# Latent attention in a four-stage transformer kernel: order of the first head, banks, output buffers, and where row statistics are taken

**Profile.** One profiled execution on the slowest core, in us unless ns is written; L12 is line 12 of the kernel. 1 busy time (PEld: TensorE's weight loads), 2 busy tenths in 40 slices (PEclk: granted clock), 3 DMA queues, 4 the chain that ended last, 5 costly groups with the idle time before them and its releaser, 6 DMA issues.

```text
span 2736.4 us, 32350 instructions
## 1 busy us (share of the span) xinstructions
PE 2497.5 (91%) x12000; PEld 1862.2 (68%) x12004; DVE 1470.3 (54%) x2807; ACT 1338.6 (49%) x2219; POOL 277.2 (10%) x217
## 2 busy tenths in 40 slices
PE   3699999999956678888999999999999999999999
PEld 2355555655533455556888888888888888888887
DVE  5555555545388656664565555444444444444444
ACT  2355555545357454444655444444444444444444
POOL 4111010100023244430000000000000000000000
PEclk9699999999978789999999999999999999999999
DMA  2000000000010000002000000000000000000000
GB/s 89 0 1 1 1 1 1 1 1 1 1 32 1 18 18 2 2 1 51 8 12 12 12 12 12 12 12 12 12 12 12 12 12 16 13 12 1 9 24 31
DMA packets 48288, 33.94 MB, mean 12 GB/s; under 512 B 22736, under 2 KB 43652, under 8 KB 48004
## 3 DMA queue, kind: packets, MB, share of 16 engines
q1 hardware_dynamic: 48132, 31.87, 4.1%
HBM read 27.26 MB, written 4.19 MB: 11 GB/s over the span
## 4 chain that ended last, share of the span: by engine, by line
PE 53%; DVE 0%; DMA 0%; ACT 0%; issue 0%; DVEq 0%
PE psum L2266 26%; PE psum L2281 18%; PE psum L2283 9%; PE psum L2241 0%; PE psum L1020 0%; DMA first<-in_L_ffn_W_dram 0%; PE psum L2249 0%; ACT WS L2169 0%; DVE X L2107 0%; DVE X L2113 0%; DVE ZE L1010 0%; DVE zT_lo L2045 0%; ACT zT_hi L2174 0%; DVE WS L2032 0%; ACT hF L2201 0%; ACT GT L2180 0%
## 5 line engine op out<-in xcount | busy, mean ns | idle before, releaser
L2281 PE MATMUL psum<-WS,hS_hi 128*128 128x512 f32 x2048 | 748.8, 399 | 0.0
L2201 ACT ACTIVATE hF<-psum,b 128x512 f32<-128x512 f32 x512 | 352.8, 689 | 727.8 <-PE psum L2266 727.7
L2083 DVE TENSOR_TENSOR hS_lo<-hF,hS_hi 128x512 fp32r<-128x512 f32 x512 | 348.4, 690 | 665.6 <-ACT hS_hi L2204 665.1
L2266 PE MATMUL psum<-zT_hi,WS 128*128 128x512 f32 x2048 | 643.2, 395 | 2.5 <-DVE zT_lo L2045 2.5
L2283 PE MATMUL psum<-WS,hS_lo 128*128 128x256 f32 x2048 | 573.0, 280 | 0.0
L2281 PEld LDWEIGHTS psum<-WS,hS_hi 128*128 128x128 f32 x2048 | 384.3, 188 | 99.8 <-DVE X L2113 10.1
L2283 PEld LDWEIGHTS psum<-WS,hS_lo 128*128 128x128 f32 x2048 | 386.1, 189 | 21.3
L2266 PEld LDWEIGHTS psum<-zT_hi,WS 128*128 128x128 f32 x2048 | 349.2, 188 | 70.4 <-issue 2.8
L2204 ACT ACTIVATE hS_hi<-psum,b 128x512 fp32r<-128x512 f32 x512 | 349.1, 682 | 0.0
L2266 PE MATMUL psum<-zT_lo,WS 128*128 128x512 f32 x1024 | 319.9, 393 | 0.0
L888 PE MATMUL psum<-PR,V 128*65 128x512 f32 (+1 forms) x576 | 295.0, 593 | 0.0
(11 more groups left out here) (331 smaller groups left out, 2985.1 us busy)
## 6 DMA issues: line engine op xcount, KB each, us to landing
first<-in_L_ffn_W_dram SPq DMA_DIRECT2D x64, 256.0 KB, 2.7
X<-in_x_dram SPq DMA_DIRECT2D x4, 1024.0 KB, 11.5
out_dram<-X SPq DMA_DIRECT2D x8, 512.0 KB, 2.9
QB<-RW SPq DMA_DIRECT2D x128, 0.5 KB, 1.7
b<-in_L_ffn_b_dram SPq DMA_DIRECT2D x1, 1024.0 KB, 5.8
H<-in_L_ffn_w_down_dram SPq DMA_DIRECT2D x1, 704.0 KB, 6.6
H<-in_L_ffn_w_gate_dram SPq DMA_DIRECT2D x1, 640.0 KB, 4.3
H<-in_L_ffn_w_up_dram SPq DMA_DIRECT2D x1, 640.0 KB, 5.5
```

Of the source, the lines that this page charges most:

```text
L2083: dve.tensor_tensor(hS["lo"][:, m % NH, :], hF[:, m % 2, :], f32(hS["hi"][:, m % NH, :]), ALU.subtract).then_inc(s["hs"], 1)
L2201: act.activation(hF[:, m % 2, :], bank[4 + m % 2][:], ACT.Gelu_apprx_tanh, bias=bias)
L2266: i = pe.matmul(bank[4 + m % 2][:], w1(x, e % 2, kk, f), zT[y][:, kk, c * CH:(c + 1) * CH], start=j == 0, stop=j == 5)
L2281: pe.matmul(bank[t].rearrange("p (x d) -> p x d", x=2), hS["hi"][:, m % NH, t * P:(t + 1) * P], w2_both(e % 2, f), start=f == 0, stop=False)
```

**Old kernel.**

| what | us |
|---|---|
| median time | 2741.07 |
| the profiled execution, its time | 2738.09 |
| its span | 2736.4 |
| TensorE matmul busy | 2497.5 (91%) |
| VectorE busy | 1470.3 (54%) |
| ScalarE busy | 1338.6 (49%) |
| GpSimd busy | 277.2 (10%) |
| granted TensorE clock, 80 to 120 us | 0.50 |
| granted TensorE clock, 250 to 700 us | 1.00 |
| TensorE busy in 20 to 40 us | 0.0 of 20 |
| TensorE busy in 80 to 120 us | 17.3 of 40 |
| TensorE busy in 250 to 700 us | 430.7 of 450 |
| last small transfer of the quantised FFN, behind its weights, landed | 764.75 |

**Reference program.**

```python
x = x + _L0_xattn_ref(ctx_768, _layernorm(x), mask, ...)   # latent attention: 4 heads of 64, queries from x,
                                                           # keys and values from 77 context rows and the 1024 rows of x
x = x + _L0_ffn_ref(_layernorm(x), ...)                    # FFN with x, weights and hidden values rounded to 8 bits
x = x + _L1_xattn_ref(_layernorm(x), ctx_768, ...)         # 16 heads of 16 over the context
x = x + _L1_ffn_ref(_layernorm(x), ...)                    # 8 experts, every one on all rows, gated
```

**Modification.** The setup keeps the statistics and roots of batch 0 alone. Those of batches 1, 2 and 3, and batches 0 and 1 of the quantised FFN's, are taken inside the latent attention. Head 0's chunks are turned in the order 0, 3, 1, 4, 2, the first two beside the last projections, into five banks of PSUM; its coarse scores alternate between banks 0 and 1 and banks 2 and 3, and its context scores use bank 6. The bias addition of batch 0 on GpSimd waits for the first row of maxima. The last four output pairs alternate between two buffers, and each is turned before the one ahead of it is projected. The chains of counting semaphores (`Link`) go on from block to block.

```diff
@@ setup
-            for b in range(B):
-                pool.wait_ge(s_var, b + 2)
-                ...  (roots of batch b)
+            pool.wait_ge(s_var, 2)
+            x_roots(k, pool, link, 0)
-            dve.wait_ge(s_x, B * 16)
-            for b in range(B):
-                x_stats(k, dve, link, s_var, b)
+            dve.wait_ge(s_x, 16)
+            x_stats(k, dve, link, s_var, 0)
@@ latent_attention
+    FIRST = (0, 3, 1, 4, 2)
+    def head_bank(v, c):
+        return bank[(6, 7)[c % 2] if v else (0, 2, 5, 1, 3)[c]]
+    def coarse_bank(v, t):
+        return 0 if v else 2 * (t % 2)
+    def context_bank(v):
+        return bank[3 if v else 6]
+    def out_parts(r):
+        return lnS if r >= 4 * B - 4 and r % 2 == 0 else OS
@@ GpSimd
+            def first_roots(b):
+                pool.wait_ge(s["stat"], b)
+                x_roots(k, pool, link, b)
+                pool.sem_inc(s["rs"], 1)
+            first_roots(1)
             for b in range(B):
                 for j in range(NK):
                     inverse_norm(b * NK + j)
+                if b == 0:
+                    pool.wait_ge(s["rk"], 1)
                 add_bias(b)
+                if b and b + 1 < B:
+                    first_roots(b + 1)
+            for b in range(B - 2):
+                ...  (inverse root of batches 0 and 1 for the quantised FFN)
@@ VectorE
                 split_ln(p)
+                if p == 0:
+                    dve.wait_ge(k.s_x, (B - 1) * 16)
+                    x_stats(k, dve, link, s["stat"], 1)
...
-            for c in range(5):
+            for c in FIRST[:2]:
                 low_turned(0, c)
-            for r in range(2):
-                context_max(0, r)
+            for n in tiles_of(NP - 2):
+                normalise(n)
+            mean_squares(NK - 1)
+            for c in FIRST[2:4]:
+                low_turned(0, c)
+            normalise(NK - 1)
             for t in range(TB):
                 coarse_max(0, t)
+                if t == 0:
+                    low_turned(0, FIRST[4])
+                if t in (1, 2):
+                    context_max(0, t - 1)
...
                     if st == 13:
                         norm_out(2 * u)
+                    if st == 14 and u % H0 == H0 - 1:
+                        x_stats(k, dve, link, s["stat"], (2, 3, 0, 1)[u // H0])
@@ ScalarE
                 keep_v(p)
+                if p == NP - 2:
+                    for c in FIRST[:2]:
+                        high_turned(0, c)
-            for c in range(5):
+            for c in FIRST[2:]:
                 high_turned(0, c)
@@ TensorE (its projections take in FIRST[:2] in the same way)
-                if n:
+                if v:
                     pe.wait_ge(s["cd"], n)
+                elif t >= 2:
+                    pe.wait_ge(s["cd"], t - 1)
...
             turn_out(last)
             turn_sums(2 * NU - 1)
+            turn_out(last + 1)
             project_out(last)
-            turn_out(last + 1)
+            turn_out(last + 2)
             project_out(last + 1)
-            turn_out(last + 2)
+            turn_out(last + 3)
             project_out(last + 2)
-            turn_out(last + 3)
             project_out(last + 3)
@@ quantised_ffn, VectorE
-            for b in range(B):
+            for b in range(2, B):
                 x_stats(k, dve, link, s["stat"], b)
```

More of the change, by code:

```diff
@@ L75, in __init__ @@
         self.bank = [self.psum[:, i, :] for i in range(8)]
+        self.s_link = {n: self.sem(f"s_{n}") for n in ("dve", "pool")}
+        self.links = {}
     def sb(self, name, shape, dt=F32, ctx=None):
@@ L84, in sb_twice, with link @@
         return early_one, self.sb(*second, ctx)
+    def link(self, eng, name):
+        last = self.links.get(name)
+        self.links[name] = Link(eng, self.s_link[name], last.base + last.n if last else 0)
+        return self.links[name]
     def sem(self, name):
         return self.ctx.enter_context(self.nc.semaphore(name))
-def take_wait(k, act, n):
-    act.wait_ge(k.s_taken, n + 1)
-    act.activation(k.taken[:], k.ones[0:1, 0:1], ACT.Copy).then_inc(k.s_taken, 1)
 def f32(ap):
@@ L151, in setup @@
     k.ones = k.sb("ones", [P, P])
-    k.taken = k.sb("taken", [1, 1])
     k.mhalf = k.sb("mhalf", [P, 72])
@@ L202, in setup @@
     s_small = k.sem("s_small")
-    s_x = k.sem("s_x")
+    s_x = k.sem("s_x0")
+    k.s_x = k.sem("s_x")
     s_ident = k.sem("s_ident")
@@ L207, in setup @@
     s_lo = k.sem("s_lo")
-    s_dve = k.sem("s_dve0")
-    s_pool = k.sem("s_pool0")
     s_var = k.sem("s_var0")
@@ L222, in _ @@
             for b in range(B):
-                sp.dma_start(k.X[:, b * TB:(b + 1) * TB, :], xv[:, b * TB:(b + 1) * TB, :]).then_inc(s_x, 16)
+                sp.dma_start(k.X[:, b * TB:(b + 1) * TB, :], xv[:, b * TB:(b + 1) * TB, :]).then_inc(k.s_x if b else s_x, 16)
             for i, name in enumerate(("L0_xattn_ln_l_g", "L0_xattn_ln_l_b")):
@@ L242, in _ @@
         def _(pool):
-            link = Link(pool, s_pool)
+            link = k.link(pool, "pool")
             link(pool.memset(k.ident[:], 0.0))
@@ L253, in _ @@
             inverse_root(pool, link, k.crstd[0:C, :], k.cvar[0:C, :], k.mhalf[0:C, 0:B])
-            mh = k.mhalf[:, 0:TB]
-            for b in range(B):
-                pool.wait_ge(s_var, b + 2)
[L257 to L262, removed]
+            pool.wait_ge(s_var, 2)
+            x_roots(k, pool, link, 0)
         @block.scalar
@@ L282, in _ @@
         def _(dve):
-            link = Link(dve, s_dve)
+            link = k.link(dve, "dve")
             dve.wait_ge(s_w, 5 * 16)
@@ L336, in latent_attention @@
     names = ("z zt lnf ls pj pv qk vk ssr rn qn tc th tl cc cm cs cd mn rt rk rd sc ex av ou ot on o2 oh ol yo xa bo "
-             "dve init").split()
+             " stat rs").split()
     s = {n: k.sem(f"a_{n}") for n in names}
@@ L347, in latent_attention, with place @@
     TURNS = {1: 0, 2: 1, 3: 2, 4: 3, 5: 4}
+    FIRST = (0, 3, 1, 4, 2)
     COARSE = {7: 0, 8: 1, 9: 2, 11: 3, 12: 4, 13: 5, 15: 6, 16: 7}
+    def place(v, c):
+        return 5 * v + (c if v else FIRST.index(c)) + 1
+    def head_bank(v, c):
[6 more added lines that the diff above has]
+        return lnS if r >= 4 * B - 4 and r % 2 == 0 else OS
     def off(kt):
@@ L399, in _ @@
         def _(pool):
[L400 to L404, removed]
+            link = k.link(pool, "pool")
+            link(pool.memset(f32(KA[:, :, C:KOFF]), 0.0))
+            link(pool.memset(f32(KB[E0:E0 + 1, :, :]), 1.0))
+            link(pool.memset(V[:, :, :, :, E0:E0 + 1], 1.0))
+            pool.sem_inc(s["rs"], 1)
             def inverse_norm(n):
@@ L422, in _ @@
                     inverse_norm(b * NK + j)
+                if b == 0:
+                    pool.wait_ge(s["rk"], 1)
                 add_bias(b)
+                if b and b + 1 < B:
+                    first_roots(b + 1)
+            for b in range(B - 2):
+                pool.wait_ge(s["stat"], B + b)
+                sl = slice(b * TB, (b + 1) * TB)
+                inverse_root(pool, link, k.rstd[:, sl], k.var[:, sl], k.mhalf[:, 0:TB])
         @block.vector
         def _(dve):
-            link = Link(dve, s["dve"])
+            link = k.link(dve, "dve")
             def z(pr):
@@ L431, in z @@
                     dve.wait_ge(s["zt"], pr)
+                if pr >= NP:
+                    dve.wait_ge(s["rs"], pr // NP + 1)
                 for n in tiles_of(pr):
@@ L477, in low_turned @@
             def low_turned(v, c):
-                dve.wait_ge(s["th"], 5 * v + c + 1)
-                src = bank[(6, 7)[c % 2]]
+                dve.wait_ge(s["th"], place(v, c))
+                src = head_bank(v, c)
                 if c < 3:
@@ L491, in context_max @@
                 dve.wait_ge(s["cc"], 2 * v + r + 1)
-                cv = bank[3][:, 0:TC * KOFF].rearrange("p (t c) -> p t c", c=KOFF)[:, :, 0:C]
+                cv = context_bank(v)[:, 0:TC * KOFF].rearrange("p (t c) -> p t c", c=KOFF)[:, :, 0:C]
                 b = v // H0
@@ L500, in coarse_max @@
                 dve.wait_ge(s["cs"], TB * v + t + 1)
-                dve.tensor_reduce(mc[:, t:t + 1], k.psum[:, 0:2, :], AX.XY, ALU.max).then_inc(s["cd"], 1)
+                c = coarse_bank(v, t)
+                dve.tensor_reduce(mc[:, t:t + 1], k.psum[:, c:c + 2, :], AX.XY, ALU.max).then_inc(s["cd"], 1)
             def less_max(v, half):
@@ L521, in split_out @@
                 dve.wait_ge(s["oh"], r + 1)
-                dve.tensor_tensor(OS["lo"][:].rearrange("p t k q -> p (t k q)"), bank[out_pair_bank(r)][:],
-                                  f32(OS["hi"][:]).rearrange("p t k q -> p (t k q)"), ALU.subtract).then_inc(s["ol"], 1)
+                parts = out_parts(r)
+                dve.tensor_tensor(parts["lo"][:].rearrange("p t k q -> p (t k q)"), bank[out_pair_bank(r)][:],
+                                  f32(parts["hi"][:]).rearrange("p t k q -> p (t k q)"), ALU.subtract).then_inc(s["ol"], 1)
```

(90 more changed lines are left out.)

7 lines of the change are left out of this document (removed).

**Outcome.** Change in run time: -1.4%.

The kernel after takes 2700.52 us (median of four executions, 2697.81 to 2701.52), beside 2740.49 us for the kernel before on the same chip (2737.61 to 2742.2). The ratio is 0.9855, with a 95% interval of 0.984 to 0.9869, so it is faster by 1.3 to 1.6%. The profiled execution took 2697.81 us, its span is 2695.9 us.

What follows compares the result with a forecast made beforehand. TensorE was taken to bound the head loop, but small-step chains on VectorE, ScalarE and GpSimd the places changed. Gains 15 + 17.5 + 4 + 7 less 3 gave 40.5 us, so 2700.5 us, range 2688 to 2713.

Steps and rivals of the forecast that it cites:

- Setup: Roots of four batches end one after another, 30.1 to 45.1 us; only the first stays, so 15.0 us go.
- First head: Preparation of head 0: context-key normalisation, coarse maxima on two bank pairs, early turns and four banks; together 17.5 us saved.
- some 5 us: Head 0's preparation: turning two chunks early and the others through four banks hides some 5 us more.
- The bank term: Head 0's eight coarse maxima, 2.60 us apart, come about 1.3 us apart on two bank pairs: about 8 us saved.
- The bias term: Context-key normalisation took 5.13 us beside GpSimd's bias addition, which now comes later: about 4.5 us saved.
- Tail: Attention's end: output pairs waited 1.41 us for the low half; two buffers remove three waits and some copying: 4 us.
- Quantised FFN: At its start two batches' statistics go, 8.4 us, but weights' landing and ScalarE's chain are close behind: 7 us.
- about 1 us of stall each at three of them: 3 us: Head loop: four statistics of 4.2 us sit inside, VectorE half idle; stalls at three of them cost 3 us.
- The forecast's rival: Head loop: four 4.2 us stalls each halve the clock some 20 us; 2754 us; 2% chance of slower by over 0.2%.

**Why the prediction was right in its sum and wrong in some of its terms.**

The main cause of the gain is that work on VectorE and GpSimd, for which TensorE waited, was taken off four serial stretches: 45.0 us of waiting went there (15.37 in the setup, 17.97 ahead of head 0, 3.60 in the tail, 8.02 at the quantised FFN's start), and 6.0 us came back as waits and half clock inside the loop over heads. TensorE's own busy time did not change (2497.5 and 2496.1 us). The forecast was 2700.5 us and the measurement 2700.52 us; that the two agree so closely is luck. The cost inside the loop was forecast 3 us too small and the gains 1.5 us too small, and another 1.5 us came behind the FFN's first product, where the code is the same and seven traces of it scatter by 3.5 us. Within the first head's term two parts too large and one too small made up for each other.

**Setup, forecast 15, measured 15.4.** The step was that three batches' roots, 5 us each, stand one after another on GpSimd ahead of the first projection. The trace after shows the attention 15.37 us earlier, 0.4 of it because VectorE no longer waits for all of x. With those batches put back into the setup the kernel took 2715.16 us. The forecast also let batch 1's statistics fit into VectorE's gaps beside the projections at no cost. That held: the stretch from the first projection to head 0's first score took 51.49 us with them and 52.06 without.

**First head, forecast 17.5, measured 18.0.** The parts, each measured by undoing it alone and comparing this stretch with the kernel after: the second pair of banks 6.5 us (forecast 8; the last four maxima 1.27 us apart and 2.60 on one pair), the held-back bias addition 2.3 us (forecast 4.5), the two chunks turned beside the projections 4.2 us. These sum to 13.0 us. Two further traces in which the code of this stretch is the same took 51.90 and 52.00 us, so each part may be 0.4 to 0.5 us smaller. The other 5 us or so are left to the new chunk order and the five banks, which were not tried apart, and to what the parts do to each other. The forecast gave the early turns and the chunks' own banks "some 5 us" together, for which 9 are left, and so its sum came right by parts that miss in both directions. The bank term missed by about what TensorE then waited for a transfer ahead of head 0's first score: 1.58 us in the kernel after, none on one pair of banks. The bias term was mis-sized because the forecast took the whole 5.13 us of the slow normalisation. In the new order it would have met only the second half of the bias addition, 2.40 us.

The slow normalisation is a wait for GpSimd, not work. It took 5.13 us where four bias additions ran from 82.69 to 87.60 us beside it (kernel before), 2.40 us where only their last 2.1 us overlapped (bias addition not held back), and 0.41 us alone. In both cases beside them it ended within 0.3 us of the last addition. The Trainium skill's page "SBUF — State Buffer" says, in its section on the two separate sides, that VectorE and GpSimd share one port pair under an exclusive lock, and that a VectorE instruction with two SBUF inputs blocks fully while a GpSimd instruction that reads SBUF, and started first, holds it. The traces agree: both instructions have two SBUF inputs, and the shorter one ended behind the longer. How many additions it waits for differs. The held-back additions now stand beside the subtraction that forms the second row of maxima, which also has two SBUF inputs and takes 0.16 us alone. It took 0.43 us in the kernel after and 1.22 us with the statistics moved to step 17. Both times it ended 0.01 to 0.03 us behind the one addition beside which it had started, though in the kernel after a further addition followed. The normalisation, a longer instruction, did not get through between two additions; why is open. GpSimd in the kernel before, GpSimd in the kernel after, and both engines with the statistics at step 17:

```profile
82.69 4.91 POOL L417 TENSOR_TENSOR X<-X,bo 128x512 f32<-128x512 f32 x4
```

```profile
83.14 1.26 POOL L423 TENSOR_TENSOR X<-X,bo 128x512 f32<-128x512 f32 x1
```

```profile
83.73 1.27 POOL L423 TENSOR_TENSOR X<-X,bo 128x512 f32<-128x512 f32 x1
83.81 1.22 DVE L532 SCALAR_TENSOR_TENSOR MN<-mc,m 128x4 f32<-128x4 f32 x1
```

**Tail, forecast 4, measured 3.6.** Two buffers let the next pair be turned while one is projected. TensorE's waits for the low halves went from three of 1.41 us to one of 0.94 us. It rests on the two traces alone; no run undid it.

**Quantised FFN, forecast 7, measured 8.0.** The forecast held back 1.4 us for the weights' landing and for ScalarE's chain. With the two batches' statistics put back the stretch grew by 8.01 us, so neither took a part of it that shows. But nothing is left ahead of them. In the kernel after the last weights, issued at 726.62 us, landed 6.8 us later, at about 733.4, and VectorE began its weight maxima at 733.52; with the statistics of batches 2 and 3 moved away too it would, by these numbers, wait for the weights. In the last third of the stretch VectorE waits for ScalarE as well, but by under 0.3 us at a time and in both kernels.

**The step that failed: "about 1 us of stall each at three of them: 3 us".** With the statistics inside them heads 3, 7 and 11 were 3.6, 1.9 and 1.9 us longer, 7.4 together. Of head 3's 3.6 us 2.0 are the statistics and 1.6 a stretch at half clock. In two variants that have the same statistics at the same place, one with all coarse maxima of head 0 on one pair of banks and one with its first two chunks turned late, the clock did not fall there, and head 3 took 34.67 and 34.65 us beside 36.24 in the kernel after and 32.62 before. So the term is 5.9 us (2.04, 1.93 and 1.92) in place of 3. That VectorE is half idle said nothing of it: step 14 of a head's 18 stands between the coarse maxima of tiles 5 and 6, and TensorE's coarse score of tile 7 waits for the maximum of tile 6, which stood behind 4.1 us of statistics. It waited 2.08 us in head 3. With the same statistics three steps later, behind the last maximum, the heads took 32.65, 35.20 and 35.25 us, as in the kernel before. Head 15, which prepares no further head, took the fourth batch for nothing (27.73 us beside 27.74). The forecast's rival, that stalls drop the clock for 20 us each, did not come. Only head 3 shows a half-clock stretch behind its stall, of about 3.4 us, and that in three of the five traces that have this stall. In the kernel before a like stretch stood in head 2 without such a stall and cost 1.4 us, so the loop as a whole lost 6.0 and not 7.4 us.

The change at step 17 would be the better one by the heads' own times, but its median was only 3 us lower (2697.53 us), within the scatter of the runs. In its profiled execution the clock was at half for longer in heads 0 and 6. Head 0's part of that, 2.0 us, belongs to the execution, since nothing ahead of head 3 differs from the kernel after. Whether head 6's 1.4 us belongs to the schedule stays open.

**What to carry to other kernels.**

Work that an engine does while nothing else can run is worth nearly its whole duration when it moves beside other work (8.0 of 8.3 us for the two batches at the quantised FFN's start), even if that engine looks half idle over the kernel; read the serial stretches one by one and add them up. When such work moves into a pipelined loop, its price is not its duration (4.1 us a batch here) but the time by which it delays the instruction that the bounding engine waits for next (1.9 or 2.0 us here), so put it behind the last such instruction of a round. When two things are undone one at a time, compare the stretch in the trace as well as the total, since a gain of 6 us in a stretch may show as 4 in the end. Compare it with other traces of unchanged code as well: here such stretches scattered by 0.5 to 3.5 us.

**What the runs showed of the hardware.**

TensorE's clock fell to half (1.2 GHz) once inside the loop over heads in six of eight profiled executions: at 226 us in the kernel before, at 240 to 242 us in the kernel after, with the bias addition early and with the FFN's statistics put back, at 354 us with the statistics at step 17, and at 373 us with those of three batches in the setup. With one pair of banks and with the late turns it did not fall there. Each stretch was about 3.4 us long. The windows of TensorE in the kernel after and in the kernel before (stretch, length, PE busy and count, PE clock, DMA share, GB/s):

```profile
236.00:240.00 4.00, 2.66 (x9) 1.00 0.01 0
240.00:244.00 4.00, 3.26 (x7) 0.59 0.00 0
244.00:248.00 4.00, 4.00 (x17) 0.99 0.03 4
```

```profile
221.00:225.00 4.00, 3.43 (x13) 1.00 0.00 0
225.00:229.00 4.00, 4.00 (x9) 0.59 0.00 0
229.00:233.00 4.00, 4.00 (x14) 0.98 0.00 0
```

Ahead of the first TensorE was busy for 2.66 of 4 us, and ahead of the second for 3.43 of 4 us, so the second did not follow a long wait. The longest wait in the 10 us ahead of it was the one of 0.57 us below, a wait for a coarse maximum that recurs through the loop at full clock. The wait of 2.08 us did not settle it either: it stands in the same place on one pair of banks, and there the clock stayed at full. What makes the clock fall here stays open. TensorE in the kernel before, and on one pair of banks:

```profile
223.13 0.71 PE L842 MATMUL psum<-KA,QA 128*128 128x512 f32 x2 [0.57 <-DVE mc L501]
```

```profile
246.96 0.70 PE L881 MATMUL psum<-KA,QA 128*128 128x512 f32 x2 [2.08 <-DVE mc L524]
```

A head with such a stretch was 1.4 to 1.6 us longer (head 2 took 37.83 us in the kernel before and 36.43 in the kernel after, head 6 took 40.39 us with the statistics at step 17 and 39.02 in the kernel after, head 3 took 36.24 us in the kernel after and 34.67 on one pair of banks). While head 0 was prepared the clock was at half for most of the time in every run, TensorE being busy for 12.3 of 20.0 us in the kernel after (64.3 to 84.3 us), and it came back once the heads ran. A serial stretch is paid a second time in this way, as its few products take longer. With the statistics of three batches in the setup the clock came back for a moment while head 0 was prepared and fell again, and a pair of coarse scores took 0.71 us at full clock and 1.19 us at half:

```profile
97.64 0.71 PE L881 MATMUL psum<-KA,QA 128*128 128x512 f32 x2 [1.08 <-DVE mc L525]
...
100.11 1.19 PE L881 MATMUL psum<-KA,QA 128*128 128x512 f32 x2 [0.42 <-DVE mc L525]
```
